# One program block, and part of the down products as three fp32r products, in an attention and expert-layer kernel

### Which function is being tuned?

```python
x = layernorm(x + attention(x))     # 16 heads of 8, softmax over 1024 keys
x = layernorm(x + ffn(x))
def ffn(xf):                        # 8192 tokens
    shared = silu(xf @ sw1) * (xf @ sw3) @ sw2            # 128 -> 256 -> 128
    s = sigmoid(xf @ router_w.T); top 2 of s + bias       # 8 experts
    comb = the two scores over their sum, 0 elsewhere
    h = gelu(einsum('nd,edh->neh', xf, ew1))              # 128 -> 128, every expert
    y = einsum('neh,ehd->ned', h, ew2)
    return shared + einsum('ned,ne->nd', y, comb)
```

### What does the change do?

The three blocks become one: each engine runs its part of the projection, of the fallback and of the attention in one stream, and the branch on the bound is taken inside it. TensorE issues the first two triples of scores, after two more warm-up products, ahead of the last step of the bound. GpSimd signals after its branch, and the exponents wait for that signal.

In the tail, three experts a chunk (chunks 0 to 6) or six (chunks 7 to 15) have their down as three fp32r products. Their gated activations are split: the high half by ScalarE, the low half by VectorE. The low half of x moves from GpSimd to VectorE, the last norm from VectorE to ScalarE (scale and bias; GpSimd makes the bias). The downs follow seven ups behind, and the activations have a ring of six places.

```diff
-PROJECT_WARM_UP = 5
+PROJECT_WARM_UP = 8
+H_RING = 6
+PART_RING = 4
+BOUND_WARM_UP = 2
...
+                pe.wait_ge(qk_out, 2 * B)
+                for _ in range(BOUND_WARM_UP):
+                    pe.matmul(psum[:, 0], ident[:], qk_all[:, 0, 0, 0:NC], start=True, stop=True)
+                pe.wait_ge(v_out, B)
+                for k in range(AHEAD):
+                    scores_of(pe, k).then_inc(scores, 1)
                 pe.wait_ge(above_out, 1)
...
+                pool.wait_ge(loose_out, 1)
                 with pool.If(pool.value_load(loose[:], min_val=0, max_val=HEADS) > 0):
                     rounds(pool, B, body)
                     pool.wait_ge(m_store, GROUPS * 16)
+                    pool.wait_ge(scores_again, 1)
+                pool.memset(neg_half[:], -0.5).then_inc(shifts_final, 1)
...
             def scalar_attention(act):
+                act.wait_ge(shifts_final, 1)
...
+                    if k in (1, 2):
+                        act.wait_ge(shift_stored[k - 1], B // 2 * 16)
...
+                        if last and w == STAGES:
+                            dve.tensor_copy(e2_hi, e2[:]).then_inc(e2_split, 1)
+                            dve.wait_ge(e2_split, 1)
+                            dve.tensor_tensor(e2_lo, e2[:], e2_hi, ALU.subtract).then_inc(e2_split, 1)
...
-            LAG = 6
+            LAG = 7
...
+            def in_parts(u):
+
+                return (1, 4, 7) if u <= GATES_AT[-1] else (0, 1, 3, 4, 6, 7)
...
+                def last_power(n):
+
+                    pool.wait_ge(var_in[1], n + 1)
+                    wait(pool, normed, n)
+                    pool.tensor_tensor(rstd_2[:, 1], ve_2[:, 1], neg_half[:], ALU.pow).then_inc(rstd_made, 1)
+                    pool.wait_ge(rstd_made, n + 1)
+                    pool.tensor_tensor(shifted[:], mean_2[:, 1], rstd_2[:, 1], ALU.mult).then_inc(std_out[1], 1)
...
+                    elif n - 1 in in_parts(u):
+                        i = part_number(u, n - 1)
+                        pe.wait_ge(e2_split, 2)
+                        pe.wait_ge(h_lo_out, i + 1)
+                        for k, (w, h) in enumerate(((e2_hi, h_hi), (e2_hi, h_lo), (e2_lo, h_hi))):
+                            mm = pe.matmul(y, w[:, n - 1], h[:, i % PART_RING], start=False,
+                                           stop=(n == E and k == 2))
...
+                def make_hi(u, e):
+
+                    i = part_number(u, e)
+                    act.wait_ge(scaled, E * u + e + 1)
+                    if i >= PART_RING:
+                        act.wait_ge(down, down_of(i - PART_RING))
+                    act.activation(h_hi[:, i % PART_RING], act_h[:, (E * u + e) % H_RING],
+                                   ACT.Copy).then_inc(h_hi_out, 1)
+
+                def last_norm(u):
...
+                        ins = act.activation(o_t[:, v, t], banks(OUT_BANK)[:, t], ACT.Identity,
+                                             bias=shifted[:, t:t + 1], scale=rstd_2[:, 1, t:t + 1])
...
+                def make_lo(u, e):
...
+                    dve.tensor_tensor(h_lo[:, i % PART_RING], act_h[:, (E * u + e) % H_RING],
+                                      h_hi[:, i % PART_RING], ALU.subtract).then_inc(h_lo_out, 1)
+
+                def split_lo(n):
+
+                    dve.wait_ge(x_hi_out, n + 1)
+                    wait(dve, up, UPS * (n - 1))
+                    dve.tensor_tensor(xl[:, n % 2], x1T(n), xh[:, n % 2], ALU.subtract).then_inc(x_lo_out, 1)
```

More of the change, by code:

```diff
@@ L125, in seq_postln_moe_kernel @@
         xh, xl = (parts[:, 0, i].rearrange("p (u n) -> p u n", u=2) for i in range(2))
+        e2_hi, e2_lo = (parts[:, 1, i].rearrange("p (e c) -> p e c", c=C) for i in range(2))
         x_t = sb("x_t", [P, 2, CT, C])
@@ L167, in seq_postln_moe_kernel @@
         w_split = sem("w_split")
+        e2_split = sem("e2_split")
         x_biased = sem("x_biased")
@@ L195, in seq_postln_moe_kernel @@
         v_out = sem("v_out")
+        scores = sem("scores")
+        scores_again = sem("scores_again")
+        shifts_final = sem("shifts_final")
         v_ready = sem("v_ready")
@@ L228, in load_k, with units_of, scores_of @@
                              k_rows[bass.ds(g * GROUP + j, 1)].rearrange("h r n -> (h r) n")).then_inc(k_in[u], 16)
+        UNITS = ITS * STEPS * GROUP
+        TRIPLES = -(-UNITS // TRIPLE)
+        AHEAD = 2
+        def units_of(k):
+            return range(TRIPLE * k, min(TRIPLE * (k + 1), UNITS))
+        def scores_of(pe, k):
+            for i in units_of(k):
+                s, j = divmod(i, GROUP)
+                it, s = divmod(s, STEPS)
+                (u, c), t = divmod(s // NT, CH), s % NT
+                if j == 0 and c == 0 and t == 0:
+                    pe.wait_ge(q_in[u], 16 * (it + 1))
+                    pe.wait_ge(k_in[u], K_LOADS * (it + 1))
+                rows = slice(ROWS * j, ROWS * (j + 1))
+                mm = pe.matmul(psum[:, i % (2 * TRIPLE)], k_sb[rows, u, t * P:(t + 1) * P].bitcast(F32R),
+                               q_sb[rows, u, c * NC:(c + 1) * NC].bitcast(F32R),
+                               start=True, stop=True)
+            return mm
         def widen_v(pool, it, u):
@@ L237, in seq_postln_moe_kernel @@
             x_sb = sb("x_sb", [C, 2, N], ctx=ctx)
-            w_in = sem("w_in", ctx)
-            x_in = [sem(f"x_in{i}", ctx) for i in range(2)]
+            w_in = sem("w_in")
+            x_in = [sem(f"x_in{i}") for i in range(2)]
             k_abs = sb("k_abs", [C, 2], ctx=ctx)
@@ L247, in seq_postln_moe_kernel @@
             above = sb("above", [HEADS, 1], ctx=ctx)
[L248 to L264, removed]
+            k_abs_out = sem("k_abs_out")
+            bound_out = sem("bound_out")
+            bound_mm = sem("bound_mm")
+            bound_max = sem("bound_max")
+            b_step = sem("b_step")
+            above_out = sem("above_out")
+            above_mm = sem("above_mm")
+            loose_out = sem("loose_out")
+            h_one = sem("h_one")
+            h_done = sem("h_done")
+            head_out = sem("head_out")
+            qk_mm = sem("qk_mm")
+            v_mm = sem("v_mm")
+            qk_out = sem("qk_out")
+            id_one = sem("id_one")
+            id_done = sem("id_done")
             qk_ps = psum[:, 0:4, :].rearrange("p (s b) n -> p s (b n)", s=2)
@@ L267, in seq_postln_moe_kernel, with sync_project @@
             b_ps = psum[:, 6:8, :].rearrange("p b n -> p (b n)")
-            block = ctx.enter_context(nc.Block())
-            @block.sync
-            def _(sp):
+            def sync_project(sp):
                 sp.dma_start(w_sb[:], w_qkv).then_inc(w_in, 16)
@@ L290, in _, with tensor_project @@
                 unrolled(B // 2, body)
-            @block.tensor
-            def _(pe):
+            def tensor_project(pe):
                 pe.wait_ge(id_done, 1)
@@ L331, in _, with scalar_project @@
                 unrolled(B // 2, body)
+                pe.wait_ge(qk_out, 2 * B)
[4 more added lines that the diff above has]
+                    scores_of(pe, k).then_inc(scores, 1)
                 pe.wait_ge(above_out, 1)
                 pe.matmul(b_ps[0:1, 0:1], ones_h[:], above[:], start=True, stop=True).then_inc(above_mm, 1)
-            @block.scalar
-            def _(act):
+            def scalar_project(act):
                 def load_x(it, u):
@@ L372, in _, with vector_project @@
                 unrolled(B // 2, body)
-            @block.vector
-            def _(dve):
+            def vector_project(dve):
                 dve.wait_ge(h_done, 1)
@@ L410, in _, with gpsimd_project @@
                 dve.tensor_copy(loose[:], b_ps[0:1, 0:1]).then_inc(loose_out, 1)
-            @block.gpsimd
-            def _(pool):
+            def gpsimd_project(pool):
                 pool.memset(ident[:], 1.0).then_inc(id_one, 1)
@@ L432, in seq_postln_moe_kernel @@
         with ExitStack() as ctx:
-            mx = sb("mx", [P, 2, NT, GROUP], ctx=ctx)
+            mx = sb("mx", [P, NT, GROUP], ctx=ctx)
             shift = sb("shift", [GROUP, D, N], F32R, ctx=ctx)
@@ L437, in seq_postln_moe_kernel, with sync_fallback @@
             km = q_sb[:, 1]
[L438 to L446, removed]
+            qk_in = sem("mqk_in")
+            q_again = sem("q_again")
+            s_mm = sem("ms_mm")
+            s_max = sem("ms_max")
+            m_tr = sem("m_tr")
+            m_split = sem("m_split")
+            m_zero = sem("m_zero")
+            m_step = sem("m_step")
+            m_store = sem("m_store")
             TILES = GROUP * NT
             LOADED = 2 * GROUP * 16
+            MAX_LEAD, SPLIT_LEAD = 2, 1
             s_ps = psum[:, 0:4, :].rearrange("p (s b) n -> p s (b n)", s=2)
             t_ps = psum[:, 4:6, :].rearrange("p b n -> p (b n)")
-            block = ctx.enter_context(nc.Block())
-            @block.sync
-            def _(sp):
+            def sync_fallback(sp):
                 def body(b, first, last):
@@ L466, in _ @@
```

(185 more changed lines are left out.)

### What did one profiled run look like?

How to read it: one execution, slowest core, us unless ns; L and a number is a source line. 1 busy time by engine, 2 the same in 40 slices (tenths; PEclk the granted TensorE clock), 3 DMA queues, 4 the chain that set the end, 5 groups by cost and what they waited for, 6 DMA issues and landing times.

```text
span 1290.8 us, 19975 instructions
## 1 busy us (share of the span) xinstructions
PE 1241.1 (96%) x7964; PEld 486.4 (38%) x7964; DVE 470.8 (36%) x1306; ACT 1065.1 (83%) x935; POOL 97.0 (8%) x108
## 2 busy tenths in 40 slices
PE   8779999999999999999999999999999999999997
PEld 5422223223323322323232323232323656666664
DVE  4302003222322332232232314222232687767765
ACT  5579999999999999999999999999998343433332
POOL 1000000000000100000000000000000121111111
PEclk9979999999999999999999999999999999999999
DMA  6505202311402131041123112212111233332430
GB/s 233 188 20 163 70 29 63 102 38 30 136 30 63 54 115 39 29 129 36 38 77 117 38 30 99 67 38 95 41 35 65 79 134 148 115 146 115 147 139 25
DMA packets 48385, 108.25 MB, mean 84 GB/s; under 512 B 7456, under 2 KB 26784, under 8 KB 46240
## 3 DMA queue, kind: packets, MB, share of 16 engines
q1 hardware_dynamic: 47136, 102.72, 24.2%
q10 hardware_dynamic: 1152, 4.19, 1.0%
HBM read 73.08 MB, written 33.82 MB: 83 GB/s over the span
## 4 chain that ended last, share of the span: by engine, by line
PE 53%; ACT 28%; issue 11%; DVE 2%; POOL 0%; POOLq 0%; ACTq 0%; DVEq 0%
ACT p_sb L911 28%; PE psum L837 19%; PE psum L820 11%; PE psum L1049 9%; PE psum L1071 7%; PE psum L1068 2%; PE psum L845 1%; PE psum L558 1%; PE psum L574 1%; DVE act_h L1158 1%; PE psum L1079 0%; DVE o_t L1166 0%; PE psum L551 0%; DVE st L588 0%; PE psum L567 0%
## 5 line engine op out<-in xcount | busy, mean ns | idle before, releaser
L911 ACT ACTIVATE p_sb<-psum 128x1536 f32<-128x1536 f32 (+1 forms) x683 | 919.6, 1617 | 10.7 <-PE psum L820 10.7
L837 PE MATMUL psum<-p_sb,v_w 128*32 128x512 f32 x4096 | 547.2, 606 | 0.1
L820 PE MATMUL psum<-q_sb,k_sb 32*128 32x512 f32 x2048 | 345.2, 497 | 31.5 <-ACT p_sb L911 22.8
L820 PEld LDWEIGHTS psum<-q_sb,k_sb 32*128 32x128 f32 x2048 | 128.9, 182 | 500.4 <-ACT p_sb L911 482.4
L1049 PE MATMUL psum<-parts,w_hi 128*128 128x512 f32 x384 | 178.6, 546 | 0.0
L1133 ACT ACTIVATE act_h<-psum 128x512 f32<-128x512 f32 x128 | 76.4, 597 | 122.0 <-PE psum L1049 120.3
L947 DVE COPY o_sb<-psum 128x512 f32<-128x512 f32 x64 | 44.3, 692 | 360.8 <-PE psum L837 360.8
L1071 PE MATMUL psum<-act_h,e 128*128 128x512 f32 x256 | 130.9, 594 | 1.0 <-DVE act_h L1158 0.8
L837 PEld LDWEIGHTS psum<-p_sb,v_w 128*32 128x32 f32 x4096 | 80.6, 108 | 126.9 <-issue 125.9
L1049 PEld LDWEIGHTS psum<-parts,w_hi 128*128 128x128 f32 x384 | 71.0, 189 | 71.1 <-issue 67.6
L950 DVE RECIPROCAL r_sb<-psum 128x16 f32<-128x16 f32 x64 | 16.5, 258 | 219.3 <-PE psum L845 219.3
(11 more groups left out here) (101 smaller groups left out, 718.7 us busy)
## 6 DMA issues: line engine op xcount, KB each, us to landing
q_sb<-q_rows SPq DMA_DIRECT2D x32, 512.0 KB, 3.6
qk_all<-comb_rows SPq DMA_DIRECT2D x8, 2048.0 KB, 7.3
q_rows<-parts SPq DMA_DIRECT2D x24, 512.0 KB, 5.0
k_rows<-parts SPq DMA_DIRECT2D x24, 512.0 KB, 5.0
k_sb<-k_rows SPq DMA_DIRECT2D x128, 96.0 KB
q_sb<-comb_rows SPq DMA_DIRECT2D x8, 1024.0 KB, 4.4
k_sb<-comb_rows SPq DMA_DIRECT2D x8, 1024.0 KB, 6.6
x_sb<-in_xT ACTq DMA_DIRECT2D x8, 512.0 KB, 5.9
```

The costliest lines, as they stand in the source:

```text
L820: mm = pe.matmul(psum[:, i % (2 * TRIPLE)], k_sb[rows, u, t * P:(t + 1) * P].bitcast(F32R), q_sb[rows, u, c * NC:(c + 1) * NC].bitcast(F32 ...
L837: mm = pe.matmul(psum[32 * j:32 * j + 32, 6 + o % 2], v_w[:, u, t, j, :], p_sb[:, (first_unit + j) % P_RING, :], start=(t == 0), stop=(t = ...
L911: act.activation(p_sb[:, at:at + len(units), :], psum[:, bank:bank + len(units), :], ACT.Exp).then_inc(exps, 1)
```

### How fast was the old version?

| | |
|---|---|
| time, median of 3 runs | 1295.06 us (1290.72 to 1295.45) |
| profiled execution, its own time | 1292.43 us |
| span of that execution | 1290.8 us |
| busy: TensorE, ScalarE, VectorE, GpSimd | 96%, 83%, 36%, 8% |
| from 100 to 900 us: TensorE, ScalarE busy | 779.54, 798.01 of 800 us |
| exponents of the attention (L911) | 919.6 us |
| one VectorE operation on 128x512 (gates, L1158, from 1150 to 1270 us) | 691 ns with q_sb, 751 with qk_all, 806 with k_sb |
| one of the four last norms of a chunk, VectorE (L1166), same stretch | 405 ns |
| low half of x, GpSimd (L1027); power, GpSimd (L682), same stretch | 1585 ns; 1389 ns |
| one ScalarE operation on 128x512 (Gelu, L1133) | 597 ns |

### What was predicted before the run?

Bounds: the block turn before the attention, ScalarE in the attention (length kept), TensorE in the tail. Start 6 plus tail 9 gave 15 us off about 1294: 1279 us, range 1271 to 1288.

### Did it help?

The edit saved 0.54% of the run time.

The kernel takes 1283.63 us (median of 16 runs, 1281.92 to 1289.88) against 1290.56 us before, measured beside it: a ratio of 0.9946, 95% interval 0.9934 to 0.9958. That is about 7 us less, where 15 were forecast. The profiled execution has a span of 1281.8 us, 9.0 us shorter than that of before. The traces differ by 2 us more than the medians, since the profiled execution of before, at 1292.43 us, lay 1.9 above its median.

A forecast was written before the change was run, and what follows sets the result against it.

The forecast's parts named there:

- ScalarE has room: Tail: ScalarE could take the work moved to it; no wait on ScalarE was priced.
- 9 us off the tail: Tail: 75 converted downs give 12 us if TensorE stays the limit; less 3 us of waiting, 9 remain.
- 3 for TensorE waiting on VectorE: Tail: 3 us taken off the 12 us gain, for TensorE waiting on VectorE in order.
- The price of a down: Tail: an fp32 down takes 0.86 us on the chain, three fp32r products 0.70, so each converted down gives 0.16.
- VectorE as the feared limit: Tail rival: VectorE limits, chunks last 18.4 us instead of 17.4, 16 us added, start returns 6: 1304 us; slower 0.04.
- The start: Projection to attention: one block, early scores and TensorE kept at work give about 6 us.
- the turn between blocks: Between projection and attention: with one block and scores already made, the first exponent starts 4 to 5 us earlier.
- the cold clock: First five exponents: about 1.8 us lost to a cold start, most of it back with TensorE kept at work.

### Why was the prediction half right?

**The step that failed: "ScalarE has room", and 9 us off the tail.** The tail was to lose 9 us: 12 for 75 downs at three fp32r products instead of one fp32 product, less 3 for TensorE waiting on VectorE. It lost 0.3 us (296.63 to 296.32). The step put no wait on ScalarE, because ScalarE was not full. ScalarE did have room by its busy time, 11.90 of 20 us. What it lacked was a good order. The change put the last norm of the previous chunk on ScalarE between its fourth and fifth Gelu, and the norm needs a bias that GpSimd makes at the end of a chain (statistics on VectorE, power 1.39 us, product 0.32 us). In a late chunk ScalarE idled up to 2.90 us for it, 37.2 us in all over 14 chunks, with finished ups waiting behind; gates and low halves came late in turn, and TensorE idled 5.10 us over the seven chunks from 8 to 15. A late chunk came to 17.37 us against 17.43, which looks like "no effect" and is a gain of 1 us and a loss of the same size. With the norm three Gelus later and nothing else changed, the wait is gone, a late chunk lasts 16.42 us, the tail loses 10.0 us (286.66) and the kernel takes 1274.72 us, 0.9875 of before: **the main cause of the lost gain is this wait in ScalarE's order.** The Trainium skill, page "PSUM — Partial Sum Buffer", section "Engine vs sequencer instructions", says that the queues of ScalarE, VectorE and GpSimd are strictly first in, first out. The trace agrees: no Gelu passed the waiting norm, 4.9 us from one to the next.

**The price of a down was right.** It was put at 0.16 us; with the norm late, taking away the conversion (downs as three fp32r products) costs 0.17 us for each of the 42 downs of seven late chunks. Ahead of chunk 8, though, it brings nothing even then (143.46 us without, 143.91 with): TensorE has 2.68 us less work there and waits 3.1 us for low halves from VectorE. Ahead of the longest of these waits, 1.50 us, VectorE worked without a gap, with routing work in its order before the low half. The 3.1 us come close to the 3 that the forecast took off for TensorE waiting on VectorE. That the tail with the norm late lost 10.0 us, close to the 9 forecast, is still in part luck: 7.9 of them are the conversion (294.57 to 286.66), and the other 2.1 (296.65 to 294.57) come from the work moved between the engines and the order around it, which had no term.

**VectorE as the feared limit.** It was seen as nearly full and named as the way to a slower kernel. In the late chunks it was not the limit: the same 99 us of its work fit into 114.94 us instead of 121.58 once the norm had moved in ScalarE's order. In the early chunks it did hold TensorE at times, by the 3.1 us above. With the norm moved back to VectorE the stretch to chunk 8 took 151.87 us instead of 146.05, and the kernel 1286.85 us, about 3 more than the change as it was.

**The start: near the forecast, by other parts.** Forecast were 6 us, 4 to 5 from the turn between blocks and most of 1.8 from the cold clock. The medians gained 7: with the start changed and the old tail kept the kernel takes 1283.91 us, the same as the 1283.63 of the whole change, so the whole measured gain is the start's. The two traces differ by 8.8: 6.06 from the turn (7.22 to 1.16 us between the flag that decides on the fallback and the first exponent), 0.80 from the first exponents, and 1.98 from a projection that ended earlier, which had no term. Those 1.98 vary from execution to execution: in the five traces of kernels with the new start the flag came between 59.03 and 61.49 us, against 62.81 in the one trace of before. The first eight products after the warm-up took 5.90 us before and 4.46 after, but between 3.67 and 5.90 in the other four with the same added warm-up. What shortened the projection, the added warm-up products or the transfers of x, was not tried alone.

**The clock.** Most of the 1.8 us was to come back with TensorE kept at work; 0.8 did. The granted clock still fell to the lower level (1.2 of 2.4 GHz), only later and for a shorter time: 0.50 from 66 to 78 us before, 0.81, 0.50 and 0.83 in the three stretches of 2 us from 64 to 70 after. TensorE had been busy 1.14 of the 4 us from 60 to 64, before the fall.

The range of 1271 to 1288 us held 1283.63, but with less than half of the 15 us forecast as gain, and for another reason than the 3 us allowed for VectorE. The forecast of 1279 was counted from 1294, and the kernel before took 1290.56 beside the new one: from there, 15 us less are 1275.6.

### What carries over to other kernels?

Before work is moved to an engine with room, look not only at its busy share but at the place in its order: an operation that waits for a chain over two other engines belongs behind the work that the bottleneck needs next. When a change with a sound price brings nothing, look in the chain of waits for a piece that was not there before; an equal time can be a gain and a loss of one size. A turn between program blocks can be read as the gap between the last result of one and the first work of the next, here 6.4 us until TensorE began and 7.22 until the first exponent, against 1.16 in one block with the scores made ahead.

### What did the runs show of the hardware?

VectorE beside GpSimd: before, a gate operation of 0.69 us that started at 1241.50 while GpSimd split x (from 1240.51, 1.58 us) took 1.14 us and ended 0.55 us after GpSimd's did. The Trainium skill, page "SBUF — State Buffer", section "SBUF: two separate sides", says that the two engines share a pair of ports under an exclusive lock, held for a whole instruction. The trace agrees in the order of the ends; the 0.55 us are less than the 0.69 that the operation takes alone, so it does not show that it stood still until GpSimd's end. With that work off GpSimd the gates took 685 ns on average with qk_all, where they had taken 731. Four norms of 128x128 cost ScalarE 1.50 us and VectorE 1.37, so the move itself saved no time, only VectorE's.
